# Two graph layers on one core: first metadata by DVE, zeroing in small pieces beside the refills, four record buffers

## The edit

DVE writes the metadata of the first 16 chunks straight into the stage, where a DMA did it before; the copies on the `stage_in` semaphores fall by 16 each. The zeroing of `records` reads a zeroed tile in four pieces of 442 elements per partition, in place of one row of 1768; ACT's queue issues 8 of the 25 blocks, and then the loads of x and of the weights, which stood in SyncE's queue before. SyncE issues the other 17 blocks, two behind each of the early refills. `rec` has four buffers in place of two, so the unrolled loops take four tiles, and `hslot`, `gath` and `msg` share memory with other tiles.

```diff
+    NREC = 4
...
-        rec = sb("rec", [P, 2, TC, REC])
+        rec = sb("rec", [P, NREC, TC, REC])
...
-        hslot = sb("hslot", [P, 4, D])
+        hslot = ohd
...
-            for par in range(2):
-                body(0, par)
-            with eng.Fori(1, T // 2) as tt:
-                for par in range(2):
-                    body(tt, par)
-            body(T // 2, 0)
+            for m in range(NREC):
+                body(0, m)
+            with eng.Fori(1, T // NREC) as q:
+                for m in range(NREC):
+                    body(q, m)
+            body(T // NREC, 0)
+
+        def zero_tile(eng, t, done):
+
+            at = records[t * P * TC:(t + 1) * P * TC, :].rearrange("(p j) r -> p (j r)", p=P)
+            eng.dma_start(at.rearrange("p (a r) -> p a r", a=4),
+                          zeros[:, 0:TC * REC // 4].unsqueeze(1).broadcast_to([P, 4, TC * REC // 4])).then_inc(done, 16)
...
-            sp.dma_start(x_sb[:, 0:T - 1, :], x[0:(T - 1) * P, :].rearrange("(t p) f -> p t f", p=P)).then_inc(x_in, 16)
-            sp.wait_ge(pads_set, 2)
-            sp.dma_start(x_sb[0:NR, T - 1, :], x[(T - 1) * P:N, :]).then_inc(x_in, 16)
-            sp.dma_start(wl[:, :], W_lin).then_inc(weights_in, 16)
...
             for k in range(NSTG):
                 stage_edges(0, k)
             sp.wait_ge(pos_ready, 1)
-            for k in range(NSTG):
-                stage_meta(0, k)
+            zeroed = ZFIRST
             for n in range(FIRST):
                 for k in range(NSTG):
                     sp.wait_ge(scattered[k], (n + 1) * 16 * STG)
                     stage_edges(n + 1, k)
                     stage_meta(n + 1, k)
+                    for t in range(zeroed, min(T, zeroed + 2)):
+                        zero_tile(sp, t, zeros_rest)
+                    zeroed = min(T, zeroed + 2)
...
-                def load_records(t, par):
-                    if par:
-                        sp.wait_ge(zeros_first, 16 * ZFIRST)
-                        sp.wait_ge(zeros_rest, 16 * (T - ZFIRST))
+                def load_records(t, m):
                     sp.wait_ge(rec_free, t + 1)
                     at = records[bass.ds(t * (P * TC), P * TC), :].rearrange("(p j) r -> p j r", p=P)
-                    sp.dma_start(rec[:, par, :, :], at).then_inc(rec_in[par], 16)
+                    sp.dma_start(rec[:, m, :, :], at).then_inc(rec_in[m], 16)
...
-            pool.memset(rec[:, 1, :, :], 0.0).then_inc(rec_zero, 1)
+            pool.memset(zeros[:, :], 0.0).then_inc(zeros_set, 1)
...
             pool.wait_ge(zeros_first, 16 * ZFIRST)
+            pool.wait_ge(first_meta, 1)
             for n in range(FIRST):
                 for k in range(NSTG):
-                    pool.wait_ge(stage_in[k], n * 32 + 32)
+                    pool.wait_ge(stage_in[k], n * 32 + 16)
...
-            act.wait_ge(rec_zero, 1)
-            for t in range(T):
-                act.dma_start(records[t * P * TC:(t + 1) * P * TC, :].rearrange("(p j) r -> p j r", p=P),
-                              rec[:, 1, :, :]).then_inc(zeros_first if t < ZFIRST else zeros_rest, 16)
+            act.wait_ge(zeros_set, 1)
+            for t in range(ZFIRST):
+                zero_tile(act, t, zeros_first)
+            act.dma_start(x_sb[:, 0:T - 1, :], x[0:(T - 1) * P, :].rearrange("(t p) f -> p t f", p=P)).then_inc(x_in, 16)
+            act.wait_ge(pads_set, 2)
+            act.dma_start(x_sb[0:NR, T - 1, :], x[(T - 1) * P:N, :]).then_inc(x_in, 16)
+            act.dma_start(wl[:, :], W_lin).then_inc(weights_in, 16)
...
+                act.sem_inc(rec_free, NREC)
...
-                act.sem_inc(rec_free, 2)
...
+                if q == 0:
+                    dve.tensor_copy(stage_rows[:, :, REC].bitcast(I32), tf[:, POS, 0:UNIT])
+                    dve.tensor_copy(stage_rows[:, :, DE:REC], metaX[:, 0:UNIT, 0:MX - 1]).then_inc(first_meta, 1)
                 dve.tensor_copy(metaX[:, at, 4].bitcast(I32), tf[:, POS, at]).then_inc(pos_ready, 1)
```

More of the change, by code:

```diff
@@ L44, in build_graph_layers @@
     UNITS = C // UNIT
-    assert C % UNIT == 0 and T % 2 == 1
+    assert C % UNIT == 0 and T % NREC == 1
     table = nc.dram_tensor("node_table", [NP, D], F32, kind="Internal").ap()
@@ L77, in build_graph_layers @@
         dst_by_chunk = oh_dst.rearrange("p (c t) -> p c t", t=T)
-        rec = sb("rec", [P, 2, TC, REC])
+        rec = sb("rec", [P, NREC, TC, REC])
         stage = sb("stage", [P, NSTG, STG, ROW])
+        stage_rows = stage[:, :, :, :].rearrange("p k c r -> p (k c) r")
         metaX = sb("metaX", [P, C, MX])
@@ L127, in build_graph_layers @@
         erow = sb("erow", [P, 2, DX])
-        gath = sb("gath", [P, 2, D])
-        msg = sb("msg", [P, 2, D])
+        gath, msg = ohs[:, 0:2, :], ohs[:, 2:4, :]
         wl = sb("wl", [P, D])
@@ L155, in build_graph_layers @@
         list_pads = sem("list_pads")
-        rec_zero = sem("rec_zero")
+        zeros_set = sem("zeros_set")
+        first_meta = sem("first_meta")
         pads_set = sem("pads_set")
@@ L205, in build_graph_layers @@
         scattered = [sem(f"scattered{k}") for k in range(NSTG)]
-        rec_in = [sem(f"rec_in{k}") for k in range(2)]
+        rec_in = [sem(f"rec_in{k}") for k in range(NREC)]
         ohd_ready = sem("ohd_ready")
@@ L380, in unit, with tile_records @@
                     return sp.value_load(unitI[0:1, bass.ds(t, 1)], min_val=0, max_val=UNITS - 2)
-                def load_records(t, par):
-                    if par:
-                        sp.wait_ge(zeros_first, 16 * ZFIRST)
-                        sp.wait_ge(zeros_rest, 16 * (T - ZFIRST))
+                def load_records(t, m):
                     sp.wait_ge(rec_free, t + 1)
                     at = records[bass.ds(t * (P * TC), P * TC), :].rearrange("(p j) r -> p j r", p=P)
-                    sp.dma_start(rec[:, par, :, :], at).then_inc(rec_in[par], 16)
-                def tile_records(t, par):
+                    sp.dma_start(rec[:, m, :, :], at).then_inc(rec_in[m], 16)
+                def tile_records(t, m):
                     first, end = unit(t), unit(t + 1)
@@ L398, in tile_records @@
                             with sp.If(held == k + 1):
-                                load_records(t, par)
+                                load_records(t, m)
                     with sp.Else():
[L401 to L405, removed]
+                        load_records(t, m)
+                with sp.Fori(0, (T - 3) // NREC) as q:
+                    for m in range(NREC):
+                        tile_records(q * NREC + m, m)
+                for t in range((T - 3) // NREC * NREC, T - 3):
+                    tile_records(t, t % NREC)
                 next_units(unit(T - 3), UNITS - 2)
@@ L415, in _ @@
                         with sp.If(end == n + 1):
-                            load_records(T - 3 + q, (T - 3 + q) % 2)
-                load_records(T - 1, (T - 1) % 2)
+                            load_records(T - 3 + q, (T - 3 + q) % NREC)
+                load_records(T - 1, (T - 1) % NREC)
                 sp.wait_ge(w_stored, 1)
@@ L431, in _ @@
                 for k in range(NSTG):
-                    sp.wait_ge(stage_in[k], 32 * (FIRST + 1))
+                    sp.wait_ge(stage_in[k], 32 * FIRST + 16)
                 sp.wait_ge(gen_consts, 2)
@@ L498, in _ @@
                 for k in range(NSTG):
-                    pool.wait_ge(stage_in[k], UNITS * 32 + (16 if k == NSTG - 1 else 0))
+                    pool.wait_ge(stage_in[k], UNITS * 32 - 16 + (16 if k == NSTG - 1 else 0))
                     for c in range(STG):
@@ L521, in _ @@
             act.activation(spread[:, :, :], ident[0:T, 0:T].unsqueeze(2).broadcast_to([T, T, P]), ACT.Copy).then_inc(spread_set, 1)
-            act.wait_ge(rec_zero, 1)
-            for t in range(T):
-                act.dma_start(records[t * P * TC:(t + 1) * P * TC, :].rearrange("(p j) r -> p j r", p=P),
-                              rec[:, 1, :, :]).then_inc(zeros_first if t < ZFIRST else zeros_rest, 16)
+            act.wait_ge(zeros_set, 1)
[5 more added lines that the diff above has]
+            act.dma_start(wl[:, :], W_lin).then_inc(weights_in, 16)
+            act.dma_start(w1[:, :], W1).then_inc(weights_in, 16)
+            act.dma_start(w2[:, :], W2).then_inc(weights_in, 16)
+            act.dma_start(we[0:DE, :], W_edge).then_inc(weights_in, 16)
+            act.dma_start(we[DE:DE + 1, :], b_lin.rearrange("(a d) -> a d", a=1)).then_inc(weights_in, 16)
+            act.dma_start(be[DE:DE + 1, :], b_edge.rearrange("(a d) -> a d", a=1)).then_inc(weights_in, 16)
+            act.dma_start(b1s[:, :], b1.rearrange("(a d) -> a d", a=1).broadcast_to([P, D])).then_inc(weights_in, 16)
+            act.dma_start(b2s[:, :], b2.rearrange("(a d) -> a d", a=1).broadcast_to([P, D])).then_inc(weights_in, 16)
             def keep_list(f):
@@ L553, in _, with weigh @@
             with act.If(fast):
-                def weigh(tt, u):
```

(80 more changed lines are left out.)

## The computation

```python
def layer0(h, edge_index, edge_attr, W_lin, b_lin, W_edge, b_edge):
    h = h @ W_lin + b_lin
    row, col = edge_index
    msg = h[col] + (edge_attr @ W_edge + b_edge)
    return relu(segment_sum(msg, row, 3125))

def gcn_conv(h, row, col, w, W, b, n):
    h = h @ W
    deg = segment_sum(w, row, n)
    dinv = where(deg > 0, rsqrt(deg), 0.0)
    msg = (dinv[row] * w * dinv[col])[:, None] * h[col]
    return segment_sum(msg, row, n) + b

def reference(x, src, dst, edge_attr_64, edge_weight, ...):
    edge_index = stack([src, dst])
    h = maximum(layernorm(x), 0.0)
    x = x + layer0(h, edge_index, edge_attr_64, ...)
    h = maximum(layernorm(x), 0.0)
    # layer1: self loops added, gcn_conv, relu, gcn_conv
    return x + layer1(h, edge_index, edge_weight, W1, b1, W2, b2)
```

## Baseline

| quantity | value |
|---|---|
| time, median of 3 runs | 985.97 us (984.45 to 987.49) |
| the profiled execution: its own time, and its span | 983.73 us, 981.7 us |
| PE busy | 832.0 us (85%) |
| DVE, ACT busy | 522.5 us, 474.5 us |
| POOL busy, 416 scatters among it | 417.6 us (43%) |
| granted TensorE clock, mean | 0.898 |
| mean DMA rate | 203 GB/s |

### One profiled run, no edit

The page is one execution under the profiler, slowest core; times in us unless marked ns, Lnnn a source line. Parts: engine busy times, 40 slices in busy tenths (PEclk is TensorE's granted clock), DMA queues, the critical chain, the costliest instruction groups (busy, mean ns, idle before and its releaser), DMA issues.

```text
span 981.7 us, 19915 instructions
## 1 busy us (share of the span) xinstructions
PE 832.0 (85%) x5447; PEld 617.7 (63%) x5447; DVE 522.5 (53%) x2098; ACT 474.5 (48%) x1896; POOL 417.6 (43%) x430
## 2 busy tenths in 40 slices
PE   5767009999987897999797899899799999999997
PEld 3244008889877886888687788798344445444444
DVE  7887108999866886888576777695100001200002
ACT  1106009999966776888586777694101012000001
POOL 1007774777777777777777777300000000000000
PEclk9756559999988897999799888899899999999999
DMA  8982243656656555565565555426588888687872
GB/s 338 417 299 49 54 119 88 207 159 197 180 156 187 157 174 154 171 175 174 153 182 164 164 174 162 158 99 272 193 298 291 306 291 308 210 313 285 301 262 66
DMA packets 157202, 199.02 MB, mean 203 GB/s; under 512 B 119966, under 2 KB 123853, under 8 KB 150770
## 3 DMA queue, kind: packets, MB, share of 16 engines
q1 hardware_dynamic: 125858, 121.51, 40.1%
q10 hardware_dynamic: 18000, 62.64, 16.5%
q0 software_dynamic: 13312, 14.48, 4.9%
HBM read 118.83 MB, written 78.68 MB: 201 GB/s over the span
## 4 chain that ended last, share of the span: by engine, by line
PE 36%; POOL 28%; issue 15%; DMA 10%; SPq 9%; DVE 1%; ACT 1%; POOLq 0%; DVEq 0%; ACTq 0%
POOL records L477 28%; PE acc L882 28%; DMA stage<-metaX 5%; DMA records<-stage 5%; SPq L325 3%; SPq L337 3%; PE acc L816 2%; PE acc L821 1%; PE acc L776 1%; PE acc L759 1%; PE acc L811 1%; DMA rec<-records 1%; DVE z_sb L1242 1%; PE acc L761 1%; SPq L341 0%
## 5 line engine op out<-in xcount | busy, mean ns | idle before, releaser
L477 POOL DMA_INDIRECT records<-stage x416 | 414.0, 995 | 207.5 <-issue 121.2
L816 PE MATMUL acc<-ohw,ohd 128*128 128x128 f32 (+1 forms) x1300 | 283.9, 302 | 0.0
L1122 DVE TENSOR_SCALAR ohd<-iotaD,rec 128x128 f32<-128x128 f32 x650 | 199.2, 307 | 152.4 <-DMA rec<-records 109.7
L882 PE MATMUL acc<-arena,hslot 128*128 128x512 f32 (+1 forms) x700 | 270.8, 550 | 5.2 <-ACT hslot L650 5.2
L604 ACT ACTIVATE arena<-acc 128x256 f32<-128x256 f32 x625 | 237.5, 380 | 49.1 <-PE acc L821 42.7
L811 PE MATMUL acc<-ohs,ohd 128*128 128x128 bf16 (+1 forms) x650 | 150.1, 231 | 104.0 <-ACT edge_buf L606 52.0
L821 PE MATMUL acc<-rec,ohs 128*128 128x66 f32 x1300 | 232.4, 262 | 0.0
L560 ACT ACTIVATE ohw<-ohs,rec 128x128 f32<-128x128 f32 x450 | 182.1, 405 | 100.3 <-DVE ohs L1123 100.3
L882 PEld LDWEIGHTS acc<-arena,hslot 128*128 128x128 f32 x700 | 126.1, 191 | 149.9 <-issue 149.7
L816 PEld LDWEIGHTS acc<-ohw,ohd 128*128 128x128 f32 x1300 | 213.4, 205 | 0.0
L821 PEld LDWEIGHTS acc<-rec,ohs 128*128 128x128 f32 x1300 | 212.0, 205 | 0.3
(11 more groups left out here) (171 smaller groups left out, 492.6 us busy)
## 6 DMA issues: line engine op xcount, KB each, us to landing
arena<-wmat SPq DMA_DIRECT2D x50, 1562.5 KB, 6.8
wmat<-arena ACTq DMA_DIRECT2D x75, 390.5 KB
records<-rec ACTq DMA_DIRECT2D x25, 884.0 KB, 21.1
rec<-records SPq DMA_DIRECT2D x25, 884.0 KB, 5.1
stage<-in_edge_attr_dram SPq DMA_DIRECT2D x103, 128.0 KB
wmat<-arena ACTq DMA_DIRECT2D x25, 391.0 KB
records<-stage POOLq DMA_INDIRECT x416
stage<-metaX SPq DMA_DIRECT2D x104, 10.0 KB
```

What stands on the lines that cost most here:

```text
L477: pool.indirect_dma_start(out=records[:, :], out_offset=bass.IndirectOffsetOnAxis(ap=stage[0:n, k, c, REC:ROW].bitcast(I32), axis=0), in_= ...
L816: pe.matmul(b[:, P:P + n], ohd[:, s, :], ohw[:, s, 0:n], start=True, stop=(j < TC - 1), skip_group_check=True)
L882: mm = pe.matmul(acc[:, lo:hi], hslot[:, k, :], wslot[:, k, lo:hi], start=first, stop=False, skip_group_check=True)
L1122: dve.tensor_scalar(ohd[:, s, :], iotaD[:, :], r[:, DE + 3:DE + 4], None, ALU.is_equal)
```

## Measured

The kernel now needs 4.0% less time.

The kernel with the change takes 947.3 us (944.82 to 947.65, 4 runs) against 986.73 us (984.45 to 987.91) for the kernel before, measured beside it. The ratio is 0.9598 with a 95% interval of 0.9573 to 0.9623. The profiled execution took 947.65 us, with a span of 945.7 us; before, the span was 981.7 us, so the traces have 36.0 us to account for.

What follows compares the result with a forecast made beforehand. The prediction took GpSimd's 416 scatters to bound the first two thirds, with the last block load and dense matmuls following. It summed 986 - 46 (start) - 13 (buffers) + 5 (zeroing between refills) = 932 us, range 920 to 948.

Steps and rivals of the forecast that it cites:

- The scatters bound the kernel up to the dense matmuls: GpSimd's 416 scatters, 73 to 626 us: whatever moves the last one moves the end; about 355 us behind it should stay.
- First scatter at 27 us, 46 us less: Kernel start: with only 8 zeroing blocks, 7.1 MB, ahead at 417 GB/s, landing near 24 us, scatters start 46 us earlier.
- DVE's metadata: Kernel start: DVE supplies the metadata whose DMA came last on SyncE's queue; counted within the 46 us, no separate size.
- Two more buffers, 13 us less: Scatter phase: more record buffers remove most of GpSimd's 16.6 us of missing metadata, 12.7 us of it at once.
- Zeroing between the refills, 5 us: SyncE's queue: 17 blocks between refills put it some 16 us behind over nine refills, mostly hidden by four stages; 5 us charged.
- The flag of the fast path: Set at 87 us, about when the 48th scatter would end, so it was to cost little.
- Scatters at 1.27 us throughout: GpSimd's scatter chain: 416 scatters from 73 to 626 us, taken at about 1.27 us each.

## Afterwards

### Why the prediction was right in direction and mechanism, and 15 us too low

The kernel became faster by 39.4 us, from 986.7 to 947.3 us. The main cause is that the first of the 416 scatters, one serial chain on GpSimd that bounds the first two thirds, starts at 32.5 us in place of 73.0 us, since only 8 of 25 zeroing blocks, and neither the x load nor a metadata DMA, stand ahead of it. How these 40.5 us divide between the shorter zeroing and the moved x load was not tried; the metadata alone was (below). With two record buffers kept and everything else changed, the kernel took 956.45 us, 28 us less than before; with the four buffers alone 976.02 us, 8 us less. The prediction was 932 us: the start 46 us earlier, 13 us for the stall that more buffers take away, and a charge of 5 us. Of the 17.7 us between its -54 us and the -36.3 us of the traces, 5.5 us are the start and 12.5 us the scatters' pace.

- **The scatters bound the kernel up to the dense matmuls: right.** The last one ends 36.2 us earlier, the span is 36.0 us shorter, and the rest keeps its 356 us.
- **First scatter at 27 us, 46 us less: right mechanism, mis-sized.** It came at 32.5 us, worth 40.5 us. The prediction took 417 GB/s for the pieces of 1768 bytes. That is the rate of the kernel before from 24.5 to 49 us, with rows of 7072 bytes and little beside them (from 24.5 to 36 us, 4.41 of 4.80 MB were zeroing). Between 5 and 24 us the kernel after moved 329 GB/s. With the blocks zeroed in whole rows again the rate was 395 GB/s beside the same edge and x loads, the first scatter came at 26.4 us, and the kernel took 936.4 us. So the form of the zeroing makes most of the miss, and the loads beside it little.
- **DVE's metadata was booked as part of the start, without a price.** It has one of its own: with the first metadata copied by DMA again, the copy took 13.45 us to land, the first scatter came at 39.3 us, and the kernel took 957.95 us, some 7 to 13 us more.
- **Two more buffers, 13 us less: right on the stall, too high on its worth.** The wait of 12.7 us is gone, and with two buffers one of 12.3 us came back. But the kernel before with four buffers gained only 8 us, since its other scatters became 4.1 us longer in sum (18.6 us above 0.96 each, against 14.5), 1.6 us of it in one beside the last of DVE's comparisons.
- **Zeroing between the refills, 5 us: near the measured 4.4 us, but by luck.** The scatters were already late there because DVE's comparisons had held four of them (last but one point). Where they came on time, with DVE's second input in PSUM, the waits for refills and zeroing were 13.7 us in sum.
- **The flag of the fast path costs little: right.** It is set at 87.6 us, and no scatter waits for it.
- **Scatters at 1.27 us throughout: wrong, and this is the step that failed.** It was taken from a part of the trace in which no long two-input DVE instruction runs beside them. A sign stood there already: 416 x 1.27 us and the stall of 12.7 us make 541 us, and the phase took 553, the rest being longer scatters. Started 40 us earlier, four of them meet DVE's four comparisons of about 2.8 us at 62 us and take 3.39, 2.37, 2.38 and 2.78 us; each ends 0.83 or 0.84 us behind a comparison. With the comparisons' second input in PSUM the scatters beside them took 0.95 or 0.96 us, with DVE's work as long as before, so the second SBUF input is what held them. That did not make this kernel faster (950.1 us), since the zeroing then set the pace up to 110 us: with DVE's hold lifted alone, the 7 us come back as waits. The Trainium skill states it in SBUF — State Buffer, section "Who interferes with whom": a DVE instruction with two SBUF inputs contends with a GpSimd instruction that reads SBUF, and the port pair that they share is an exclusive lock. The traces here agree, with 3.39 us against 0.96.
- **The rest, 5.4 us, is spread, and it has the same cause.** Between 130 and 560 us the scatters of the kernel after take 17.2 us more than 0.96 us each, 13.4 us of it in 41 that are longer than 1.05 us; before, it is 11.8 us, 7.7 us of it in 26. Beside each of these 67 runs a DVE addition of 0.4 to 0.5 us with both inputs in SBUF, mostly that of the edge sums, and each scatter ends 0.82 to 0.85 us after the addition has ended, as the four did behind the comparisons. It depends on the moment: in the kernel after, the 41 additions start from 0.27 us before to 0.15 us after the scatter's start, and 75 scatters that overlap with such an addition at other moments keep 0.95 to 0.97 us. Most of the difference falls before 300 us. No run took an input of these additions out of SBUF; the hold is read from the traces.

The sum over the terms, from the traces: -40.5 (start) - 12.7 (stall) + 7.1 (four scatters) + 4.4 (zeroing) + 5.4 (spread) = -36.3 us, against the predicted -46 - 13 + 5 = -54.

### What to carry to other kernels

When a serial chain is moved earlier, look up what the other engines and the DMA queues do at the place it moves to; its pace in its old place isn't its pace in the new one. Size a transfer's landing by the rate of its own piece size and by what shares the engines, and take small copies that gate a chain out of loaded queues. Where two limits overlap, here the zeroing and DVE's comparisons, lifting one alone may show nothing: lift the one whose wait ends last. That was the zeroing, in whole rows worth 11 us, 6 of them at the start and 4 at this place.

### What the runs showed of the hardware

- An indirect DMA's issue on GpSimd took 0.96 us alone. Beside a DVE tensor_tensor with both inputs in SBUF it lasted until 0.82 to 0.85 us after that instruction had ended: each of the four scatters beside the comparisons (2.4 to 3.4 us), and 41 scatters beside additions in the kernel after (1.06 to 1.48 us). In those 41 the addition started from 0.27 us before to 0.15 us after the scatter's start. With one input of the comparisons in PSUM, the scatters beside them took 0.95 or 0.96 us.
- A strided copy of 10 KB took 13.45 us to land while the DMA engines were full with zeroing (share 1.10), and 4.3 us when they were not (0.31).
- At full DMA engines, from 5 to 24 us, the kernels that zero in pieces of 1768 bytes moved 304 to 329 GB/s (four kernels) and those that zero in rows of 7072 bytes 395 to 402 GB/s (four kernels), other loads among them.
- The first scatter's time varied by 2 to 3 us between kernels whose code up to it is all but the same (32.5, 33.8 and 34.9 us; 26.4 and 29.1 us; 73.0 and 70.0 us). A difference of that size in a single trace's start says nothing.
